# The down product of a ternary feed-forward layer by seven products of quarters

## The edit

The blocks are now one of 4 tiles, nine of 6 and a last one of 6. The nine in the middle are computed by seven products of quarters: halves of the block's hidden tiles, halves of the output columns, and pairs of token tiles. A step `q` of eight makes four parts of `X2` with 21 matmuls (7 products x 3 tiles) in place of 24. VectorE makes the sums of sign quarters (`dt1` to `dt4`) and of `p` quarters (`ds1` to `ds4`); ScalarE copies running sums from bank to bank; the seventh product goes through SBUF and GpSimd adds it into two parts of `X2`. The first and the last block are computed as before. `p` is now float16 and carries its token's scale (GpSimd multiplies the gate by it), so that all additions into `X2` use the constant `QB`. The sign tiles of `W_d` are loaded in the first five passes of a block (2, 3, 2, 3, 2 halves).

```diff
-NB = 8
+NB = 6
+STARTS = [0, 4] + list(range(10, NH, NB))
+HT = NB // 2
+DOWN_AT = {0: [(2, 0), (2, 1)], 1: [(3, 0), (3, 1)]}
+for _b in range(1, len(STARTS)):
+    _order = (0, 3, 1, 4, 2, 5) if quartered(_b) else range(NB)
+    _halves = [(STARTS[_b] + _j, _h) for _j in _order for _h in range(2)]
+    for _n, (_lo, _hi) in enumerate(((0, 2), (2, 5), (5, 7), (7, 10), (10, 12), (12, 12))):
+        DOWN_AT[STARTS[_b] - 2 + _n] = _halves[_lo:_hi]
...
-        P = at("P", [128, NB * T], BF16, r3 + 24576)
+        P = at("P", [128, NB * T], F16, r3 + 24576)
...
+            def scale(n, gt, half):
+                gpsimd.wait_ge(s_silu, n)
+                gpsimd.tensor_mul(gt[:], gt[:], RB[:, 512 * half:512 * half + 512]).then_inc(g_gt, 1)
+
+            def add_r7(quads, q):
+                pair, o = q // 2, q % 2
+                gpsimd.wait_ge(d_r, quads + q + 1)
+                gpsimd.tensor_add(x2_part(2 * pair + 1, o + 2), x2_part(2 * pair + 1, o + 2),
+                                  R7[q % 2][:]).then_inc(g_r, 1)
+                gpsimd.tensor_add(x2_part(2 * pair + 1, o), x2_part(2 * pair + 1, o),
+                                  R7[q % 2][:]).then_inc(g_r, 1)
...
+                    for q in range(4):
+                        add_r7(quads, q)
+                    s3(n)
+                    add_r7(quads, 4)
+                    s1(n)
+                    add_r7(quads, 5)
+                    s2(n)
+                    add_r7(quads, 6)
+                    s4(n)
+                    add_r7(quads, 7)
...
+            def d_product(into, first, weights, moving):
+                for k in range(HT):
+                    mm = tensor.matmul(bank(into), weights[:, k, :], moving(k),
+                                       start=(first and k == 0), stop=(k == HT - 1),
+                                       skip_group_check=True)
+                return mm
...
+            def d7(quads, q):
+                tensor.wait_ge(v_ds3, quads // 2 + q // 2 + 1)
+                if quads + q >= 1:
+                    tensor.wait_ge(d_r, quads + q)
+                d_product(RD, True, by_tile(DS3[q // 2 % 2]),
+                          from_signs(0, 1, q)).then_inc(d_p7, 1)
...
+                d1(quads, 0)
+                tensor.wait_ge(v_dt3, HT * b)
+                d7(quads, 0)
+                p3(i)
+                tensor.wait_ge(v_dt2, HT * b)
+                d6(quads, 0)
+                d2(quads, 0)
+                for q in range(1, 8):
+                    d1(quads, q)
+                    d7(quads, q)
+                    d5(quads, q - 1)
+                    d6(quads, q)
+                    if q == 1:
+                        tensor.wait_ge(v_dt4, HT * b)
+                    d4(quads, q - 1)
+                    if q == 4:
+                        tensor.wait_ge(v_c12, i + 1)
+                    d2(quads, q)
+                    d3(quads, q - 1)
+                p1(i + 1)
+                d5(quads, 7)
+                p7(i + 1)
+                d4(quads, 7)
+                d3(quads, 7)
...
+            def dt1(b, k):
+                vector.wait_ge(s_free, emptied(L_WD[STARTS[b] + k, 1]))
+                vector.tensor_sub(d_sum(DT1, k), d_quarter(k, 1), d_quarter(k, 0),
+                                  saturate=False).then_inc(v_dt1, 1)
...
+            def ds3(quads, pair):
+                if pair >= 2:
+                    vector.wait_ge(d_p7, quads + 2 * pair - 2)
+                elif quads:
+                    vector.wait_ge(d_p7, quads)
+                vector.tensor_sub(by_tile(DS3[pair % 2]), p_quarter(pair, 0, 0),
+                                  p_quarter(pair, 1, 0)).then_inc(v_ds3, 1)
...
+            def into_rows(t, o, b_, done):
+                vector.scalar_tensor_tensor(x2_part(t, o), bank(b_), QB, x2_part(t, o),
+                                            ALU.mult, ALU.add).then_inc(done, 1)
...
+                    for q in range(9):
+                        if q in (1, 3, 5):
+                            if q == 3:
+                                vector.wait_ge(v_c12, i + 1)
+                            ds3(quads, (q + 1) // 2)
+                            ds1(quads, (q + 1) // 2)
+                            ds2(quads, (q + 1) // 2)
+                            ds4(quads, (q + 1) // 2)
+                        t, o = 2 * ((q - 1) // 2), (q - 1) % 2
+                        if q >= 1:
+                            vector.wait_ge(d_p5, quads + q)
+                            vector.wait_ge(g_r, 2 * (quads + q) - 1)
+                            into_rows(t + 1, o + 2, ZD[(q - 1) % 2], d_22)
+                            vector.wait_ge(d_p4, quads + q)
+                            vector.wait_ge(g_r, 2 * (quads + q))
+                            into_rows(t + 1, o, YD[(q - 1) % 2], d_21)
+                        if q < 8:
+                            vector.wait_ge(d_p2, quads + q + 1)
+                            into_rows(2 * (q // 2), q % 2, XD[q % 2], d_11)
+                        if q >= 1:
+                            vector.wait_ge(d_p3, quads + q)
+                            into_rows(t, o + 2, ZD[(q - 1) % 2], d_12)
...
+            def quad_seeds(i, q):
+                n = quads_before(i) + q
+                scalar.wait_ge(d_p1, n + 1)
...
+                scalar.copy(bank(YD[q % 2]), bank(XD[q % 2])).then_inc(d_y, 1)
+                scalar.wait_ge(d_p7, n + 1)
...
+                scalar.activation(R7[q % 2][:], bank(RD), AF.Identity,
+                                  scale=QB).then_inc(d_r, 1)
+                scalar.wait_ge(d_p6, n + 1)
...
+                scalar.copy(bank(ZD[q % 2]), bank(YD[q % 2])).then_inc(d_z, 1)
```

More of the change, by code:

```diff
@@ L27, with block_of, ends_block, quartered @@
 NCORES = 8
+QB = 512.0
 MAGIC = 12582912.0
+STARTS = [0, 4] + list(range(10, NH, NB))
+HT = NB // 2
+def block_of(tile):
+    return max(b for b in range(len(STARTS)) if STARTS[b] <= tile)
+def ends_block(i):
+    return i + 3 in STARTS or i + 3 == NH
+def quartered(b):
+    return 0 < b < len(STARTS) - 1
+def quads_before(i):
+    return 8 * sum(1 for j in range(i) if ends_block(j) and quartered(block_of(j + 2)))
+DOWN_AT = {0: [(2, 0), (2, 1)], 1: [(3, 0), (3, 1)]}
[4 more added lines that the diff above has]
+        DOWN_AT[STARTS[_b] - 2 + _n] = _halves[_lo:_hi]
 STAGED = []
@@ L70 @@
         plan(L_A, (_i, _part), "s")
-def ends_block(i):
-    return (i + 3) % NB == 0
 for _i in range(NW):
     if ends_block(_i):
-        plan(L_WD, (_i + 2, 0), "s")
-        plan(L_WD, (_i + 2, 1), "s")
+        for _half in DOWN_AT[_i]:
+            plan(L_WD, _half, "s")
     if _i + 2 < NW:
@@ L89 @@
     if not ends_block(_i):
-        plan(L_WD, (_i + 2, 1), "s")
+        plan(L_WD, DOWN_AT[_i][1], "s")
     if _i + 2 < NW:
         plan(L_A, (_i + 2, 3), "s")
+    if not ends_block(_i):
+        for _half in DOWN_AT[_i][2:]:
+            plan(L_WD, _half, "s")
 SLOTS = 4
@@ L178, in build_nc @@
         s_y, s_z, s_r7 = sem("s_y"), sem("s_z"), sem("s_r7")
+        d_p1, d_p2, d_p3, d_p4, d_p5, d_p6, d_p7 = (sem(f"d_p{n}") for n in range(1, 8))
+        d_y, d_r, d_z = sem("d_y"), sem("d_r"), sem("d_z")
+        d_11, d_12, d_21, d_22 = (sem(n) for n in ("d_11", "d_12", "d_21", "d_22"))
+        g_r, g_gt = sem("g_r"), sem("g_gt")
+        v_dt1, v_dt2, v_dt3, v_dt4 = (sem(f"v_dt{n}") for n in range(1, 5))
+        v_ds1, v_ds2, v_ds3, v_ds4 = (sem(f"v_ds{n}") for n in range(1, 5))
         stored = sem("stored")
@@ L267, in summed, with p_quarter, by_tile, d_quarter @@
             return bt[:].rearrange("p (n c t) -> p n c t", n=4, c=8)
+        p_tiles = P[:].rearrange("p (k t) -> p k t", k=NB)
+        def p_quarter(pair, of_pair, half):
+            at_token = 128 * (2 * pair + of_pair)
+            return p_tiles[:, HT * half:HT * half + HT, at_token:at_token + 128]
+        def by_tile(ds):
+            return ds[:].rearrange("p (k t) -> p k t", k=HT)
+        def d_quarter(k, half):
+            return WD[:, k * D + HALF * half:k * D + HALF * half + HALF]
+        def d_sum(dt, k):
+            return dt[:, HALF * k:HALF * k + HALF]
+        XD, RD, YD, ZD = (5, 6), 7, (0, 3), (1, 4)
         def x2(t):
@@ L337, in sync_program @@
                 if ends_block(i):
-                    down(i + 2, 0)
-                    down(i + 2, 1)
+                    for half in DOWN_AT[i]:
+                        down(*half)
                 if i + 2 < NW:
@@ L343, in sync_program @@
                 if not ends_block(i):
-                    down(i + 2, 0)
+                    down(*DOWN_AT[i][0])
                 if i + 2 < NW:
@@ L347, in sync_program @@
                 if not ends_block(i):
-                    down(i + 2, 1)
+                    down(*DOWN_AT[i][1])
                 if i + 2 < NW:
                     signs(i + 2, 3)
+                if not ends_block(i):
+                    for half in DOWN_AT[i][2:]:
+                        down(*half)
             for t in range(NT - 1):
```

(218 more changed lines are left out.)

65 lines of the change are left out of this document (50 added, 15 removed).

## The computation

```python
x = layernorm(x + attn(x))                 # linear scan, gates, output product
xq = activation_quant(rms_norm(x))         # 8-bit steps, one scale per token
g = silu(xq @ sign(W_g).T)                 # D = 2048, H = 8192
u = xq @ sign(W_u).T
x = layernorm(x + (g * u) @ sign(W_d).T)   # the down product
```

## Baseline

| what | before |
|---|---|
| median of 3 runs | 1757.42 us (1756.87 to 1915.83) |
| the profiled execution's own time | 1757.56 us |
| its span on the slowest core | 1756.0 us |
| PE busy | 1709.2 us, 97% |
| VectorE (DVE) busy | 744.1 us, 42% |
| ScalarE (ACT) busy | 760.7 us, 43% |
| GpSimd (POOL) busy | 514.2 us, 29% |
| chain that ended last | PE 91%, of that the quarter products (L537) 42%, the down product (L584) 22% |
| DMA share and rate, 999.3 to 1011.4 us (one pass of the loop) | 0.92, 283 GB/s |
| DMA share and rate, 931.7 to 987.2 us (a down block) | 0.14, 48 GB/s |

### Profiler output for the unedited kernel

How to read it: one execution, slowest core, us unless ns; L and a number is a source line. 1 busy time by engine, 2 the same in 40 slices (tenths; PEclk the granted TensorE clock), 3 DMA queues, 4 the chain that set the end, 5 groups by cost and what they waited for, 6 DMA issues and landing times.

```text
span 1756.0 us, 24513 instructions; the slowest of 8 cores (1749.7 to 1756.0 us)
## 1 busy us (share of the span) xinstructions
PE 1709.2 (97%) x8316; PEld 792.3 (45%) x8368; DVE 744.1 (42%) x1027; ACT 760.7 (43%) x905; POOL 514.2 (29%) x268
## 2 busy tenths in 40 slices
PE   5899999999998999999999999999999999999997
PEld 2344444444443444444444444444444444444443
DVE  2444333435875343334334333433433343343367
ACT  1333333332346723750771375076147407614733
POOL 1000000000005631660563265056226506613610
PEclk9999999999999999999999999999999999999999
DMA  9755555541346832870782386088248608724813
GB/s 288 232 199 182 179 184 184 187 160 55 108 133 204 257 115 82 263 232 1 223 262 91 105 257 214 1 240 263 73 128 250 197 1 259 244 73 144 257 74 150
DMA packets 79898, 296.36 MB, mean 169 GB/s; under 512 B 9120, under 2 KB 9248, under 8 KB 78880
## 3 DMA queue, kind: packets, MB, share of 16 engines
q1 hardware_dynamic: 77472, 285.35, 50.3%
q0 software_dynamic: 2304, 9.44, 1.7%
HBM read 286.37 MB, written 8.39 MB: 168 GB/s over the span
## 4 chain that ended last, share of the span: by engine, by line
PE 91%; DMA 3%; DVE 2%; issue 2%; POOL 1%; ACT 1%; DVEq 0%; SPq 0%; ACTq 0%; POOLq 0%
PE PS L537 42%; PE PS L584 22%; PE PS L450 6%; PE PS L407 6%; PE PS L405 5%; PE PS L413 3%; PE PS L411 3%; DMA XS<-xt 2%; PE PS L403 1%; DVE X L839 1%; PE PS L521 1%; POOL XS L367 0%; DMA STG<-wg 0%; DMA STG<-fg 0%; DVE ST L846 0%
## 5 line engine op out<-in xcount | busy, mean ns | idle before, releaser
L584 PE MATMUL PS<-WD,P 128*128 128x512 fp8e4 x2048 | 443.9, 379 | 1.2
L373 POOL TENSOR_TENSOR S<-A,A 128x1024 fp8e4<-128x1024 fp8e4 x62 | 129.3, 2085 | 1046.9 <-ACT A L904 1046.9
L584 PEld LDWEIGHTS PS<-WD,P 128*128 128x128 bf16 x2048 | 199.6, 98 | 245.6 <-issue 6.8
L904 ACT ACTIVATE A<-STG 128x1024 fp8e4<-128x1024 f32 x256 | 268.3, 1052 | 50.6 <-DMA STG<-fu 22.8
L839 DVE SCALAR_TENSOR_TENSOR X<-PS,RS,X 128x512 f32<-128x512 f32 x256 | 191.8, 749 | 223.4 <-PE PS L584 223.3
L537 PE MATMUL PS<-XQ,S 128*128 128x512 f16 x992 | 234.3, 379 | 1.1 <-DVE XQ L784 0.6
L537 PE MATMUL PS<-XQ,A 128*128 128x512 f16 x992 | 234.3, 379 | 0.0
L537 PE MATMUL PS<-BT,A 128*128 128x512 f16 x992 | 234.2, 379 | 0.0
L971 ACT COPY PS<-PS 128x512 f32<-128x512 f32 x62 | 35.4, 570 | 429.0 <-PE PS L537 429.0
L407 PE MATMUL PS<-XB,WT 128*128 128x512 bf16 x512 | 197.0, 385 | 1.6
L405 PE MATMUL PS<-XB,WT 128*128 128x512 bf16 x481 | 185.2, 385 | 0.0
(11 more groups left out here) (92 smaller groups left out, 1408.1 us busy)
## 6 DMA issues: line engine op xcount, KB each, us to landing
STG<-fg SPq DMA_DIRECT2D x128, 512.0 KB, 5.2
STG<-fu SPq DMA_DIRECT2D x128, 512.0 KB, 5.7
STG<-fd SPq DMA_DIRECT2D x128, 512.0 KB, 5.5
STG<-wo SPq DMA_DIRECT2D x32, 512.0 KB, 6.5
STG<-wf SPq DMA_DIRECT2D x30, 512.0 KB, 5.0
STG<-wg SPq DMA_DIRECT2D x30, 512.0 KB, 6.5
STG<-wi SPq DMA_DIRECT2D x30, 512.0 KB, 4.6
XS<-xt POOLq DMA_DIRECT2D x16, 576.0 KB, 26.9
```

The costliest lines, as they stand in the source:

```text
L373: gpsimd.tensor_sub(S3[i % 2][:], a[0][:], a[2][:], saturate=False).then_inc(v_s3, 1)
L584: return tensor.matmul(bank(5 + m % 3), P[:, k * T + 128 * t:k * T + 128 * t + 128], WD[:, k * D + 512 * o:k * D + 512 * o + 512], start=( ...
L904: scalar.activation(dst, STG[load % SLOTS][:], AF.Sign, saturate=False).then_inc(s_free, 1)
```

## Timing with the edit

Run time went up by 7.9%.

The changed kernel takes 1895.26 us (median of 4, 1893.53 to 1897.18) against 1757.49 us: 1.0785 times as long, 95% interval 1.0764 to 1.0807, or 138 us slower. The kernel before took 1915.83 us once, in a slower state that the chip is in at times; the ratio leaves that run out.

What follows compares the result with a forecast made beforehand. TensorE was taken to set the time where the change acts: 1757.4 us less 32.8 us of matmuls gives a floor of 1724.6 us. With 13 us of waits allowed, the prediction was 1738 us, range 1726 to 1762.

Steps and rivals of the forecast that it cites:

- The saving of matmuls: Down product: 216 of 2,048 matmuls go, 46.6 us of TensorE; 152 ahead of the last block count, 32.8 us gained.
- floor 1724.6 us: Whole kernel: 1757.4 us before, less 32.8 us of matmuls ahead of the last block, with no new waits.
- the 13 us that the prediction allowed for waits: Quartered blocks: new dependencies make 1.3 to 1.5 us of waits per block, 13 us in all.
- VectorE's work fits narrowly: Quartered block: VectorE needs 24.0 us for row additions plus 8.3 us for sums, 32.3 us in 36.3 us of TensorE.
- GpSimd's additions at 1 us: Quartered steps: two additions per step at an estimated 1 us each; with next weights' sums, near 4.1 of 4.5 us.
- VectorE and GpSimd waiting for each other: Quartered blocks: VectorE's SBUF sums wait 1 us each, 16 a block, 48.3 us; kernel near 1830 us; slower by over 2%: 0.08.
- DMA demand: Two stages of six: demand rises by a sixth, where a stage already showed a share of 0.92.

## Afterwards

### Why the prediction was wrong

**Where the time went.** The down product by quarters has 216 matmuls fewer, and TensorE's busy time should have fallen by 46.6 us. It rose by 2.6 us, and its idle time rose by 135 us; together the 138 us that the slowest core lost. Of the idle time TensorE spent 93 us waiting for VectorE's `p` sums and additions in the down product, 32 us for ScalarE's copies, and 8 us for VectorE in the last block. The main cause is that VectorE's operations with two inputs in SBUF and GpSimd's operations that read SBUF shut each other out, and that this lies on the path to TensorE. With all of GpSimd's reads in the feed-forward part turned into writes of about the same length, and VectorE's work untouched, the kernel took 1733.9 us instead of 1895.3 us: 161 us, more than the whole loss. TensorE's busy time fell by 42 us in it, with a granted clock of 0.996 instead of 0.969. VectorE's busy time fell from 1169.6 to 938.9 us: by 105 us in the sums of sign quarters, 66 us in those of `p` quarters and 62 us in the loop's products with both inputs in SBUF. The Trainium skill, "SBUF — State Buffer", section "Who interferes with whom", states just this pair, and that an operation of GpSimd that only writes is exempt; the runs agree: 1.22 us for a sum of 1,024 columns beside writes, 1.86 to 2.42 us in the mean beside reads.

**The saving of matmuls, 32.8 us on the path, floor 1724.6 us: right.** In the last block VectorE still sets the pace, with TensorE waiting 1.26 us in six of the eight rows. The row became 6.88 us instead of 7.19 us, 2.5 us in all, as the addition with a constant takes 0.69 instead of 0.75 us. So the floor was 1722 us, and the run with writes only lies 12 us above it, near the 13 us that the prediction allowed for waits. Its waits ahead of the last block are 7.4 us for ScalarE's copies and 1.0 us for `p` sums, which bring the floor within 4 us of the measured time.

**VectorE's work fits narrowly: right about the fit, wrong as a sum.** The prediction counted four sums of `p` per pair of steps at 0.5 us; alone they take 0.36 us. It left out the twelve sums of sign quarters per block altogether, 14.6 us alone (12 x 1.22) and about 26 us as measured. Three of them stand ahead of the first `p` sum. Alone they are hidden: with the writes TensorE waited 0.7 us in all for that `p` sum.

**GpSimd's additions at 1 us, 4.1 of 4.5 us a step: sized a little low, and the wrong question.** In the changed kernel they take 1.29 and 1.37 us. But whether GpSimd keeps up didn't matter: with its operations cut to 32 columns the kernel took 1736.1 us, no less than with writes of full length.

**The step that failed: VectorE and GpSimd waiting for each other, at nothing in the sum of the forecast.** The sum allowed 1.3 to 1.5 us of waits per quartered block, 13 us in all; TensorE waited 125.5 us for VectorE's sums and additions and for ScalarE's copies, 14 us a block. The prediction saw the mechanism in a product that took 811 ns where its like took 692 ns, but only as a case with a chance of 8%, priced at one microsecond for each of 16 `p` sums a block, 144 us of VectorE and 1830 us for the kernel. For those sums that was too much: they grew by 66 us in all, 0.46 us each. What the price left out is the larger part: the sign sums grew by 105 us and the loop's own products by 62 us (one of them takes 1537 ns, its like took 811 ns before). So the direction of that case was right, and the kernel was still 65 us slower than it said. The mean of 811 ns was taken where GpSimd was busy 29% of the time; the change made that 50% and put new sums of VectorE in the same stretches. Where GpSimd had no pauses, four `p` sums took 6.2 us instead of 1.4 us, and TensorE waited 3.9 us behind them. Sign sums shortened to 32 columns still took 0.56 to 1.07 us each in the mean.

**Who meets whom.** With only GpSimd's new work (scaling and seventh product) as writes the kernel took 1799 us. So 96 us go with the new reads, and 65 us more with those of the old sums, which had cost little while VectorE had little to read from SBUF. No run took the old sums away first, so the split is that of this order. Scaling on 32 columns alone gave 39 us back. The additions of the seventh product were not taken away alone.

**The clock, not in the prediction at all.** After waits of 4 to 7 us the clock was at 1.2 GHz: behind a wait of 5.67 us the mean granted clock was 0.50 from 1070.0 to 1075.5 us, and it was 1.00 from 1108.2 to 1120.0 us. The Trainium skill, "TensorE: Matmul & The Clock Gate", section "HAM oscillation — how this bites in real kernels", tells of stages that start cold after each wait for data; the trace agrees with these figures. The 42 us of busy time between the changed kernel and the run with writes only are TensorE's, though, and not all the kernel's: with matmuls put into the waits the clock was 0.99 and the time 1893 us, and TensorE waited longer for VectorE's third `p` sum of a pair (9.4 instead of 0.5 us in all). Most cores were 11 us shorter in that one run, the slowest 2 us. How much the clock costs by itself stays open, as the added matmuls can have outlasted some waits.

**DMA demand, named as a risk: not it.** In the run with writes only all loads are the same, and the kernel took 1733.9 us, near the forecast of 1738 us. That nearness is no proof of the sum, since the run leaves GpSimd's computation out.

### What to carry to other kernels

Before work is moved to VectorE or GpSimd, count the operations of VectorE with two SBUF inputs and GpSimd's reads of SBUF in the same stretch, and price each meeting with up to the whole length of the other's operation, not with its average before the change. Such waiting is booked as busy time: compare the mean length of one form (here a sum of `p` quarters took 0.35 us alone, 1.1 us in the mean of its line and 2.15 us at most) with the shortest in the run. To test it, let the one engine only write for as long: if the other's operations shrink, it was the meeting and not the work.

### What the runs showed of the hardware

- A sum of VectorE over 32 columns took 0.56 to 1.07 us in the mean beside a busy GpSimd (four kinds; 0.17 us at the shortest), where 1,024 columns took 1.22 us beside one that only writes.
- VectorE's operations with one input in PSUM (0.69 us for 512 columns) kept their length in every run.
- Filling TensorE's waits with 378 needless matmuls brought its granted clock from 0.969 to 0.99 and changed the kernel's time by 0.1%.
